# Transposing fp32 exponentials on TensorE and splitting them into bf16 halves behind the transposes, in a fused attention and channel-mix layer

## What was changed

ScalarE makes one exponential per item, in fp32. TensorE transposes that fp32 tile, with 4 transposes for 512 columns in place of 8 of bf16 data. ScalarE then copies the transposed tile from PSUM to bf16 (the high half, `weights_hi`), and VectorE subtracts that from PSUM for the low half (`weights_out`), both straight into `pT`. VectorE takes the maximum of item i ahead of the output of item i-1. GpSimd has no work per item left, and its program for the stage is the 32 `finish` calls one after another.

```diff
         def weights_t(i):
             n = items[i][3]
-            e.wait_ge(ac_hi, i + 1)
+            e.wait_ge(ac_p, i + 1)
             if i >= 2:
                 e.wait_ge(dv_pt, i - 1)
-            o = bank(2 + i % 2).bitcast(BF16)
+            o = bank(2 + i % 2)
             for kb in range(n // 128):
-                e.transpose(o[:, kb * 128:(kb + 1) * 128],
-                            phl[i % 2].ap()[:, kb * 128:(kb + 1) * 128],
-                            c_idb.ap())
-            e.wait_ge(gp_lo, i + 1)
-            for kb in range(n // 128):
-                mm = e.transpose(
-                    o[:, 512 + kb * 128:512 + (kb + 1) * 128],
-                    phl[i % 2].ap()[:, 512 + kb * 128:512 + (kb + 1) * 128],
-                    c_idb.ap())
+                mm = e.transpose(o[:, kb * 128:(kb + 1) * 128],
+                                 p_sb[i % 2].ap()[:, kb * 128:(kb + 1) * 128],
+                                 c_idf.ap())
             mm.then_inc(pe_t, 1)
...
         def weights_out(i):            # VectorE
             n = items[i][3]
-            e.wait_ge(pe_t, i + 1)
-            if i >= 2:
-                e.wait_ge(pe_pv, i - 1)
-            src = bank(2 + i % 2).bitcast(BF16)
-            if n == 512:
-                e.tensor_copy(pT[i % 2].ap(), src).then_inc(dv_pt, 1)
...
+            e.wait_ge(ac_hi, i + 1)
+            e.tensor_tensor(pT[i % 2].ap()[:, 512:512 + n],
+                            bank(2 + i % 2)[:, 0:n], pT[i % 2].ap()[:, 0:n],
+                            op=OP.subtract).then_inc(dv_pt, 1)
...
         for i in range(NI + 2):
+            if i < NI:
+                maximum(i)
             if 1 <= i <= NI:
                 weights_out(i - 1)
-            if i < NI:
-                maximum(i)
             if i >= 2:
                 accumulate(i - 2)
...
+        def weights_hi(i):             # ScalarE
+            n = items[i][3]
+            e.wait_ge(pe_t, i + 1)
+            if i >= 2:
+                e.wait_ge(pe_pv, i - 1)
+            e.copy(pT[i % 2].ap()[:, 0:n], bank(2 + i % 2)[:, 0:n]
+                   ).then_inc(ac_hi, 1)
...
             e.activation(a, bank(i % 2)[:, 0:n], AF.Abs, scale=1.0 / 32,
                          bias=s_r.ap()[:, blk:blk + 1]).then_inc(ac_abs, 1)
+            if i >= 1:
+                weights_hi(i - 1)
             e.wait_ge(dv_st, i + 1)
             if i >= 2:
                 e.wait_ge(dv_o, i - 1)
-                e.wait_ge(gp_lo, i - 1)
                 e.wait_ge(pe_t, i - 1)
...
             e.activation(p_sb[q].ap()[:, 0:n], a, AF.Exp, bias=new,
                          accum_out=s_lp.ap()[:, q:q + 1]).then_inc(ac_p, 1)
-            e.activation(phl[q].ap()[:, 0:n], a, AF.Exp, bias=new
-                         ).then_inc(ac_hi, 1)
...
-        for i in range(NI):            # GpSimd
-            n = items[i][3]
-            q = i % 2
-            e.wait_ge(ac_hi, i + 1)
-            if i >= 2:
-                e.wait_ge(pe_t, i - 1)
-            e.tensor_tensor(phl[q].ap()[:, 512:512 + n], p_sb[q].ap()[:, 0:n],
-                            phl[q].ap()[:, 0:n], op=OP.subtract
-                            ).then_inc(gp_lo, 1)
-            if i - 3 in epi_no:
-                finish(epi_no[i - 3])
-        for i in range(NI - 3, NI):
-            finish(epi_no[i])
+        for t in range(NBLK):
+            finish(t)
```

More of the change, by code:

```diff
@@ L136, in build_core @@
     p_sb = [at(f"p_sb{i}", 116 + 2 * i, [128, 512]) for i in range(2)]
-    phl = [at(f"phl{i}", 120 + 2 * i, [128, 1024], BF16) for i in range(2)]
     pT = [at(f"pT{i}", 124 + 2 * i, [128, 1024], BF16) for i in range(2)]
@@ L191, in build_core @@
     ac_hi = sem("ac_hi")
-    gp_lo = sem("gp_lo")
     pe_t = sem("pe_t")
@@ L1177, in scalar_prog @@
                          accum_out=s_lp.ap()[:, q:q + 1]).then_inc(ac_p, 1)
-            e.activation(phl[q].ap()[:, 0:n], a, AF.Exp, bias=new
-                         ).then_inc(ac_hi, 1)
             if i == NI - 4:
                 sqrt_ln2(e, 0)
+        weights_hi(NI - 1)
         def mix_hi(u, c):
```

## What the kernel has to compute

```
x = L0_attn_x                                   # (8, 4096, 1024) fp32
# attention on the layer norm of x
scores  = einsum('bqk,bsk->bqs', q, k) / 32     # q, k, v: projections of layernorm(x)
sign_mask = sign(scores); sign_mask = sign_mask + (sign_mask == 0)
masked  = where(causal, scores * sign_mask, -inf)        # = |scores| under the mask
weights = softmax(masked, axis=2)
out     = einsum('bqs,bsv->bqv', weights, v)
x = x + einsum('bqv,dv->bqd', out, Wo) + bo
# channel mix on the layer norm of x
r = sigmoid(xr @ W_r.T); k_act = relu(xk @ W_k.T) ** 2
x = x + r * (k_act @ W_v.T)          # xr, xk: mixes of a row with the row before it
```

## Where the time went without the edit

| | before |
|---|---|
| median of the timed runs | 3529.78 us |
| profiled execution | 3527.61 us |
| span of the profile (slowest core) | 3526.0 us |
| spans of the 8 cores | 3509.8 to 3526.0 us |
| granted TensorE clock by core | 0.98 |
| TensorE busy | 3363.1 us (95%) |
| VectorE / ScalarE / GpSimd busy | 1154.3 / 693.6 / 692.7 us |
| TensorE on the chain that ended last | 89% |
| DMA on that chain | 4% |

### Profiler output for the unedited kernel

How to read it: one execution, slowest core, us unless ns; L and a number is a source line. 1 busy time by engine, 2 the same in 40 slices (tenths; PEclk the granted TensorE clock), 3 DMA queues, 4 the chain that set the end, 5 groups by cost and what they waited for, 6 DMA issues and landing times.

```text
span 3526.0 us, 44433 instructions; the slowest of 8 cores (3509.8 to 3526.0 us)
## 1 busy us (share of the span) xinstructions
PE 3363.1 (95%) x16666; PEld 1595.7 (45%) x16666; DVE 1154.3 (33%) x1977; ACT 693.6 (20%) x1298; POOL 692.7 (20%) x548
## 2 busy tenths in 40 slices
PE   7999999999789999989989999998799999999999
PEld 3444444444344444444444444444244444444444
DVE  7543333321232232232232232224432343243140
ACT  3211111111111111212212221221212212222220
POOL 3146100000221111121121111111331332232141
PEclk9999999999999999999999999999799999999999
DMA  5268423113753525243243224222310110110110
GB/s 171 77 198 265 146 96 96 72 73 124 224 178 122 187 78 185 96 130 134 96 147 116 96 88 151 96 96 77 138 72 12 60 72 23 50 72 29 44 49 36
DMA packets 73647, 376.89 MB, mean 107 GB/s; under 512 B 7648, under 2 KB 7904, under 8 KB 65376
## 3 DMA queue, kind: packets, MB, share of 16 engines
q1 hardware_dynamic: 64944, 348.15, 28.2%
q0 software_dynamic: 6912, 25.17, 2.2%
q10 hardware_dynamic: 1584, 0.74, 0.1%
HBM read 277.57 MB, written 96.47 MB: 106 GB/s over the span
## 4 chain that ended last, share of the span: by engine, by line
PE 89%; DMA 4%; DVE 2%; DVEq 1%; POOL 1%; ACT 1%; issue 1%; ACTq 0%; SPq 0%; POOLq 0%
PE ps L701 6%; PE ps L700 6%; PE ps L702 6%; PE ps L621 6%; PE ps L622 6%; PE ps L623 6%; PE ps L579 6%; PE ps L581 6%; PE ps L583 6%; PE ps L552 3%; PE ps L558 3%; PE ps L539 3%; PE ps L537 3%; PE ps L541 3%; PE ps L555 3%; PE ps L685 3%
## 5 line engine op out<-in xcount | busy, mean ns | idle before, releaser
L1278 POOL TENSOR_TENSOR phl<-p_sb,phl 128x512 bf16<-128x512 f32 (+2 forms) x144 | 158.2, 1099 | 1852.1 <-ACT phl L1178 1836.9
L579 PE MATMUL ps<-K,T 128*128 128x512 bf16 (+3 forms) x1152 | 420.5, 367 | 66.8 <-DMA K<-kd 61.9
L581 PE MATMUL ps<-K,T 128*128 128x512 bf16 (+3 forms) x1152 | 419.9, 367 | 0.0
L583 PE MATMUL ps<-K,T 128*128 128x512 bf16 (+3 forms) x1152 | 419.2, 366 | 0.0
L621 PE MATMUL ps<-V,pT 128*128 128x512 bf16 x1056 | 406.7, 385 | 0.6 <-issue 0.2
L622 PE MATMUL ps<-V,pT 128*128 128x512 bf16 x1056 | 406.3, 385 | 0.0
L623 PE MATMUL ps<-V,pT 128*128 128x512 bf16 x1056 | 405.4, 384 | 0.0
L919 DVE COPY pT<-ps 128x1024 bf16<-128x1024 bf16 x120 | 83.0, 692 | 547.5 <-PE ps L599 547.5
L967 DVE SCALAR_TENSOR_TENSOR o_sb<-o_sb,s_al,ps 128x1024 f32<-128x1024 f32 x112 | 143.4, 1280 | 349.2 <-PE ps L623 349.2
L685 PE MATMUL ps<-xk,wk 128*128 128x512 bf16 x512 | 196.7, 384 | 24.2 <-POOL xk L1290 24.2
L579 PEld LDWEIGHTS ps<-K,T 128*128 128x128 bf16 x1152 | 114.2, 99 | 194.0 <-issue 77.8
(11 more groups left out here) (166 smaller groups left out, 4849.8 us busy)
## 6 DMA issues: line engine op xcount, KB each, us to landing
K<-kd SPq DMA_DIRECT2D x36, 2048.0 KB, 7.9
V<-vd SPq DMA_DIRECT2D x36, 2048.0 KB, 8.0
xa<-x SPq DMA_DIRECT2D x32, 512.0 KB, 17.8
kd<-yT SPq DMA_DIRECT2D x8, 2048.0 KB, 16.2
td<-tS SPq DMA_DIRECT2D x8, 2048.0 KB, 7.3
vd<-vS SPq DMA_DIRECT2D x32, 512.0 KB, 3.6
T<-td SPq DMA_DIRECT2D x8, 2048.0 KB, 23.2
xb<-x SPq DMA_DIRECT2D x32, 512.0 KB, 5.5
```

The lines of the kernel that those rows point to most:

```text
L579: e.matmul(out, th, hl(kk, k, 0, 0, n), start=(k == 0), stop=False)
L581: e.matmul(out, th, hl(kk, k, 4096, 0, n), start=False, stop=False)
L583: mm = e.matmul(out, tl, hl(kk, k, 0, 0, n), start=False, stop=(k == NCH - 1))
```

## Timing with the edit

Change in run time: -3.6%.

The changed kernel takes 3404.1 us (median of its undisturbed runs, 3403.2 to 3405.69), against 3527 us for the kernel before on the same chips: a ratio of 0.9639, 95% interval 0.9607 to 0.967, so 3.6% faster. The medians over all runs, 3483.48 and 3529.34 us, hold executions in which the cores of one die were slowed; they are left out of every comparison here.

A forecast was written before the change was run, and what follows sets the result against it. TensorE, busy 95% of the span and on 89% of the chain, was taken to set attention's time, so only its work and waits count. Sum: 3529.8 - 15 - 10 - 60 = about 3444 us, range 3428 to 3475.

The forecast's parts named there:

- the low half from GpSimd: In attention, TensorE's waits for the low half that GpSimd makes, 15.3 us, go altogether.
- the bf16 exponential: Mostly in diagonal chunks, TensorE's 16 waits for it, 25.4 us, each lose 0.6 us: 10 us go.
- 60 us for K: Behind diagonal chunks, a K load issued 9.6 us earlier covers nearly all of seven waits, 61.9 us: 60 us gained.
- Transposes at no cost: On TensorE, four fp32 transposes take 0.60 us against 0.62 us for eight bf16 ones, a term of about 0.
- work away from the diagonal costs nothing: Removed or added work on ScalarE, GpSimd and VectorE, busy 20 to 33%, was expected to change nothing by its busy time.
- the term for TensorE's own work: In attention, TensorE's own work hardly changes, judged from 0.60 against 0.62 us of transposes: about 0.
- The forecast way to a slower kernel: Exposed fp32 transposes cost 84 us, K stays late as its load collides with other transfers: about 3589 us; slower 0.03.

## Afterwards

### Why the time fell by more than was predicted

**The main cause was found: the kernel before loaded K too late, because of a small addition on GpSimd.** The prediction said that a finished block's bias addition stood behind a subtraction of three items later, that the K load behind each diagonal chunk waited for it, and that its earlier start would remove 60 of the 61.9 us of waits. In the changed kernel no wait for K is left. With the finish moved one item forward and nothing else, the kernel before went from 3527 to 3455.3 us; with the finish held back alone, the changed kernel went from 3404.1 to 3469.1 us and had 50.7 us of waits for K again. So this one wait is worth 65 to 72 us of the 123, with the slow matmuls behind it.

**The waits were sized right.** The prediction took off 15 us for the low half from GpSimd, 10 us for the bf16 exponential and 60 us for K. They fell by 15.3, 7.8 and 61.9 us. That the total came out at 85 to the microsecond is chance: the second was 2 us too large and the third 2 us too small.

**Transposes at no cost was right.** Four fp32 transposes take 0.60 us in the changed kernel, and an item takes 10.80 us of TensorE in steady state, against 10.81 us before. For ScalarE it was also right that work away from the diagonal costs nothing: with 144 more activations in the changed kernel it took 15 us more, and every wait for them lay at the diagonal. For VectorE no run tried it.

**What failed is the term for TensorE's own work, put at about 0.** The prediction compared the transposes alone and counted each wait at its own length; that leaves out that TensorE's matmuls ran slower behind many of the waits. The waits gave 85.0 us; the busy time of TensorE fell by 35.1 us, from 3363.1 to 3328.0. About 29 us of it are matmuls that no longer run at the lower of the clock's two levels (counted from the distances between the matmuls of attention, 31 us of excess before and 2 us after); an estimated 5 us are the restarts at 32 waits that are gone. The predicted 3444 us was 40 us too high, and the lower bound of 3428 us missed 3404 as well. The missing term could have been read from the profile before: the mean granted clock of its slowest core was 0.98, and behind an 8.28 us wait for K the matmuls of 512 columns came 0.43 us apart for 5.5 us, and then 0.22 us apart. Thirteen matmuls at twice the distance are 2.7 us lost, a third of the wait again. The stretches with less than the full clock lie behind the waits for K and behind short ones at the diagonal, and both kinds were to be removed or shortened. The share of K's waits: the busy time fell by 11.8 us when only the finish was moved forward in the kernel before, and rose by 14.5 us when only the finish was held back in the changed kernel. The short waits have the rest: a second exponential put back into the changed kernel cost 15 us for 8.7 us of waiting, and GpSimd's subtraction put back on top of it another 25 us for 13.4 us. In the first of these the clock accounts for what the waits don't, about 8 us of slow matmuls; in the second it accounts for about 4 us, the restarts for an estimated 3, and about 5 us stay open.

The Trainium skill, TensorE: Matmul & The Clock Gate, section "HAM oscillation — how this bites in real kernels", describes this: waits for DMA put TensorE at half rate, and half of the time spent so is lost. By that rule, the trace agrees: 0.43 us against 0.22 us for the same matmul, on either side of 1845.6 us in the kernel before.

**The forecast way to a slower kernel did not come about.** It had each fp32 transpose take its whole 0.27 us in the open, 84 us in all; they are pipelined as four in 0.60 us. K's transfers did not collide either: issued 15.0 us ahead, K was always there.

Beside K, 51 of the 123 us are left: 15 and 25 us as above, and about 10 us that are not explained. The kernel before with the early finish took 3455.3 us, and the changed kernel with the second exponential and GpSimd's subtraction put back took 3444.6 us. Whether VectorE's new order (the maximum ahead of the output), the fp32 transposes with the split from PSUM, or the wait that GpSimd's subtraction had before and lacks in that run makes this difference was not tried.

### What to carry to other kernels

When TensorE is 95% busy, price a wait at its length and at the busy time that goes with it, the slow matmuls behind it above all; here 85 us of waits were worth 120. Look at the granted clock in 10 us stretches around every wait that a change removes or adds. Follow a late DMA back through the queue that issues it to the last small instruction it stands behind: here one addition on an engine that was busy 20% of the span, placed one item too late in that engine's program, cost 2%. When a change empties an engine's program, ask first what else that program held up.

### What the runs showed of the hardware that was not expected

The clock fell behind quite short waits too, but not behind every one. Before, two waits of 0.84 and 0.86 us were followed by matmuls of 512 columns 0.43 us apart. The rows of the kernel before, from the TensorE timeline:

```profile
1778.56 0.38 PE L594 MATMUL ps<-c_idb,phl 128*128 128x128 bf16 x4 [0.84 <-ACT phl L1178]
1779.80 0.38 PE L599 MATMUL ps<-c_idb,phl 128*128 128x128 bf16 x4 [0.86 <-POOL phl L1278]
...
1780.78 0.63 PE L621 MATMUL ps<-V,pT 128*128 128x512 bf16 x1
1781.20 0.63 PE L622 MATMUL ps<-V,pT 128*128 128x512 bf16 x1
...
1784.25 0.33 PE L581 MATMUL ps<-K,T 128*128 128x384 bf16 x1
```

A longer pair 20 us earlier, in the same row group, was followed by no fall:

```profile
1757.70 0.38 PE L594 MATMUL ps<-c_idb,phl 128*128 128x128 bf16 x4 [2.12 <-ACT phl L1178]
1758.95 0.38 PE L599 MATMUL ps<-c_idb,phl 128*128 128x128 bf16 x4 [0.86 <-POOL phl L1278]
```

```profile
1760.00:1770.00 10.00, 10.00 (x50) 1.00 0.01 2
```

With the second exponential put back into the changed kernel, a wait of 2.06 us stands at seven places of the diagonal; the clock fell at four of them and not at the other three. In the changed kernel it fell behind none of the six waits of 1.45 us, nor behind a wait of 3.61 us for `T`, and did fall behind the one of 3.42 us. So the length of a wait alone doesn't tell whether the clock will fall. On the whole the diagonal's waits cost more than themselves: 8.7 us of them came to 15 us. In the changed kernel, with 17.6 us of them left, the clock stays at its upper level through attention up to the wait of 3.42 us, 9 us ahead of its end.
